# Attention one-hots stored by an earlier sweep and loaded back; distances and turned one-hots made for eight chunks at a time

**Profile.** One profiled execution on the slowest core, in us unless ns is written; L12 is line 12 of the kernel. 1 busy time (PEld: TensorE's weight loads), 2 busy tenths in 40 slices (PEclk: granted clock), 3 DMA queues, 4 the chain that ended last, 5 costly groups with the idle time before them and its releaser, 6 DMA issues.

```text
span 8176.8 us, 105324 instructions
## 1 busy us (share of the span) xinstructions
PE 6633.6 (81%) x25836; PEld 3915.1 (48%) x25975; DVE 5041.4 (62%) x17293; ACT 2535.1 (31%) x8212; POOL 5140.6 (63%) x5401
## 2 busy tenths in 40 slices
PE   8987888879888887888888887748888878888881
PEld 5554555534444444444443333325555456666660
DVE  7876666644344444444444444456777688888888
ACT  4760111112111111111110000002223278888886
POOL 4776777700377776777767777737777655555550
PEclk9998888889899998999995566659999989999995
DMA  1003333343455555455563333343333433333331
GB/s 55 3 21 95 105 105 105 104 96 124 138 157 157 157 158 126 146 157 157 158 142 105 105 105 105 105 95 109 111 111 111 92 83 81 81 82 82 81 76 63
DMA packets 456714, 869.26 MB, mean 106 GB/s; under 512 B 102615, under 2 KB 295100, under 8 KB 455998
## 3 DMA queue, kind: packets, MB, share of 16 engines
q0 software_dynamic: 252160, 659.72, 31.2%
q1 hardware_dynamic: 97342, 100.02, 3.7%
q10 hardware_dynamic: 106624, 102.79, 3.6%
HBM read 686.00 MB, written 176.14 MB: 105 GB/s over the span
## 4 chain that ended last, share of the span: by engine, by line
PE 45%; DMA 14%; issue 11%; POOL 10%; DVE 10%; ACT 9%; DVEq 0%; SPq 0%; ACTq 0%; POOLq 0%
PE ps L1005 18%; DMA g<-rel_d,edges 11%; POOL g L650 8%; PE ps L1216 4%; PE ps L1183 4%; ACT AY L914 3%; ACT g L914 3%; PE ps L1355 2%; POOL slots_d L636 2%; DMA g<-rows_d,edges 2%; PE ps L1364 2%; DVE AY L1644 2%; PE ps L1053 2%; ACT AY L677 1%; ACT AY L890 1%
## 5 line engine op out<-in xcount | busy, mean ns | idle before, releaser
L1644 DVE TENSOR_TENSOR AY<-AY,ps 128x256 f32 (+1 forms) x4160 | 1751.3, 421 | 2365.8 <-PE ps L1005 2341.6
L650 POOL DMA_INDIRECT g<-rel_d,edges x2496 | 2369.9, 949 | 1318.6 <-DMA rel_d<-g 489.3
L1005 PE MATMUL ps<-g,rows 128*128 128x256 f32 (+1 forms) x4160 | 1521.3, 470 | 567.6 <-DVE oh L1627 178.0
L1005 PE MATMUL ps<-g,oh 128*128 128x256 f32 (+1 forms) x4160 | 1529.0, 475 | 325.2 <-issue 111.2
L1005 PEld LDWEIGHTS ps<-g,rows 128*128 128x128 f32 x4160 | 773.5, 217 | 1321.8 <-DVE oh L1627 606.3
L1005 PEld LDWEIGHTS ps<-g,oh 128*128 128x128 f32 x4160 | 808.8, 222 | 952.7 <-issue 454.2
L650 POOL DMA_INDIRECT g<-rows_d,edges x832 | 799.0, 960 | 359.8 <-issue 135.0
L650 POOL DMA_INDIRECT g<-in_x,edges x832 | 790.9, 951 | 282.8 <-PE ps L1005 159.8
L1216 PE MATMUL ps<-AY,turned 128*128 128x512 f32 x1568 | 760.4, 609 | 0.9 <-ACT turned L677 0.9
L677 ACT ACTIVATE wt<-ps 128x512 f32<-128x512 f32 (+1 forms) x448 | 250.1, 559 | 1535.7 <-PE ps L1216 1511.8
L1627 DVE TENSOR_SCALAR oh<-col,edges 128x128 f32<-128x128 f32 x2080 | 624.0, 301 | 50.0 <-issue 49.9
(11 more groups left out here) (389 smaller groups left out, 9483.1 us busy)
## 6 DMA issues: line engine op xcount, KB each, us to landing
rel_d<-wt ACTq DMA_DIRECT2D x392, 256.0 KB, 2.4
rel_d<-g SPq DMA_DIRECT2D x49, 1024.0 KB, 4.5
g<-rel_d,edges POOLq DMA_INDIRECT x2496, 2.8
g<-in_x,edges POOLq DMA_INDIRECT x832, 2.8
g<-rows_d,edges POOLq DMA_INDIRECT x832, 2.8
g<-att_d,edges POOLq DMA_INDIRECT x416
AY<-att_d,edges POOLq DMA_INDIRECT x416
att_d<-AY SPq DMA_DIRECT2D x49, 133.0 KB, 2.3
```

Of the source, the lines that this page charges most:

```text
L650: pool.indirect_dma_start(out=g[:, j, 0:width], out_offset=None, in_=table, in_offset=bass.IndirectOffsetOnAxis(ap=edges[:, word, c:c + 1] ...
L1005: pe.matmul(sum_slot(order, j), one_hot_at(j % OHS), g[:, j, 0:width], start=True, stop=True).then_inc(s_mm, 1)
L1644: dve.tensor_tensor(tile_at(A, t, width), tile_at(A, t, width), sum_slot(order, j), ALU.add)\
```

**Timings so far.**

| What | Value |
|---|---|
| Median of 3 runs | 8159.64 us (8158.23 to 8167.77) |
| Profiled execution, its own time | 8178.62 us |
| Span of that execution | 8176.8 us |
| Busy over the span | PE 81%, VectorE (DVE) 62%, GpSimd (POOL) 63%, ScalarE (ACT) 31% |
| Third relation sweep, 4600 to 5300 us | PE 555.78, DVE 321.76, ACT 0.00, POOL 529.63 us busy; 560 gathers; granted PE clock 0.64; 105 GB/s |
| Attention, 6600 to 7800 us | PE 1027.56, DVE 1053.63, ACT 1022.15, POOL 673.62 us busy; granted PE clock 0.97; 82 GB/s |

**Computes.**

```python
def gat_layer(x, src, dst, W, att_src, att_dst, bias):
    h = (x @ W).reshape(n, H, F)                      # H = 4, F = 64
    a_src = jnp.sum(h * att_src[None], axis=-1)
    a_dst = jnp.sum(h * att_dst[None], axis=-1)
    e = jax.nn.leaky_relu(a_src[src] + a_dst[dst], 0.2)
    m = jax.ops.segment_max(e, dst, num_segments=n)
    ex = jnp.exp(e - m[dst])
    denom = jax.ops.segment_sum(ex, dst, num_segments=n)
    alpha = ex / (denom[dst] + 1e-16)
    msg = h[src] * alpha[..., None]
    out = jax.ops.segment_sum(msg, dst, num_segments=n)
    return out.reshape(n, H * F) + bias
# before it, three times, with per-relation products xr:
    agg = jax.ops.segment_sum(xr[edge_type, src], dst, num_segments=n)
    x = jax.nn.relu(agg + x @ W_root[l] + bias[l])
```

**Modification.** In the third relation sweep each half of the ring of one-hots (four chunks, 256 KB) is stored to device memory (`marks_d`) once it is made; attention loads eight one-hots (512 KB) per group into `ohb` instead of building them on VectorE. The lanes of all edges are turned once, before the third sweep, into rows in device memory (`lanes_d`); in attention a DMA spreads 1,024 of them over all 128 partitions per group (512 KB in all). ScalarE makes from them the distances of eight chunks in one instruction, and from these, by `Relu(1 - x)`, the eight turned one-hots; the transposes on TensorE and their eviction go. The distance is now the moving operand of its product and the diagonal the weights. The distances' products rotate over four PSUM banks, which were two; the two that held the transposes are free. The loading DMAs are issued by SyncE.

```diff
 NGR = NCH // GR
 GBUF = 4
 OHR = 3 * GR
-MISSES = 8
+BLOCKS = -(-NCH // P)
+SP_BANKS = (0, 1, 4, 5)
 PARTS = 3
-OH_LEAD, MISS_LEAD = 3, 2
 EX_AT, SC_LAG, MM_LAG, ADD_LAG = 3, 4, 6, 7
 NPH = 8
 
...
+        marks_d = dram("marks_d", [NGR, P, GR * P])
+        lanes_d = dram("lanes_d", [NCH, P])
...
         stage = sb("stage", [P, 2, D])
         turned = sb("turned", [P, 2, D])
...
         assert o3 <= 2 * nb2 * D
+        lanes = wt[:, :, :, :].rearrange("p (b w) k d -> p b (w k d)", b=2)
...
         o3 += OHR * P
-        ohT = Y[:, o3:o3 + GR * P].rearrange("p (s e) -> p s e", s=GR)
-        o3 += GR * P
+        ohT = rflat[:, 0:GR * P].rearrange("p (s e) -> p s e", s=GR)
         g_more = Y[:, o3:o3 + (GBUF - 2) * GR * W4].rearrange("p (s d) -> p s d", d=W4)
         o3 += (GBUF - 2) * GR * W4
-        miss = Y[:, o3:o3 + MISSES * P // 2].bitcast(BF16).rearrange("p (s n) -> p s n", s=MISSES)
-        o3 += MISSES * P // 2
+        miss = Y[:, o3:o3 + GR * P].bitcast(BF16).rearrange("p (s n) -> p s n", s=2)
+        o3 += GR * P
         kr = GR * PARTS * H
         spread_t = Y[0:kr, o3:o3 + P].bitcast(BF16).rearrange("p (s e) -> p s e", s=2)
         o3 += P
...
             return oh[:, k, :] if k < OHS // 2 else rows0[:, (k - OHS // 2) // 2, (k % 2) * P:(k % 2 + 1) * P]
+
+        def ring_half(h):
+            return rflat[:, 0:4 * P] if h else oflat
...
 
+            for n in range(NCH // 4):
+                sp.wait_ge(s_oh, NCH * L1 + 4 * (n + 1))
+                sp.dma_start(marks_d[n // 2, :, 4 * P * (n % 2):4 * P * (n % 2 + 1)], ring_half(n % 2))\
+                    .then_inc(s_marks_moved[n % 2], 16)
+
             sp.wait_ge(s_x, 2)
             sp.dma_start(node_rows(rows_d), X[:, :, :]).then_inc(s_table, 16)
             for k, n in enumerate(["L2_gnn_w_ih", "L2_gnn_w_hh"]):
...
                     .then_inc(s_att_out, 16)
+
+            def lanes_in(k):
+                if k > 1:
+                    sp.wait_ge(s_miss, k - 1)
+                sp.dma_start(lanes[:, k % 2, :], all_rows(lanes_d[GR * k:GR * (k + 1), :].rearrange("c e -> (c e)")))\
+                    .then_inc(s_lane_in[k % 2], 16)
+
+            def marks_in(k):
+                n = OHR // GR
+                if k >= n:
+                    sp.wait_ge(s_mm3, GR * (k - n + 1))
+                sp.dma_start(ohb[:, GR * (k % n):GR * (k % n + 1), :].rearrange("p s n -> p (s n)"), marks_d[k])\
+                    .then_inc(s_marks_moved[k % n], 16)
+
+            sp.wait_ge(s_lane_out, 16 * (2 if NCH % P else 1))
+            for b in range(2):
+                sp.wait_ge(s_marks_moved[b], 16 * (NCH // 8))
+            sp.wait_ge(s_att_row, NT)
+            lanes_in(0)
+            lanes_in(1)
+            for k in range(NGR):
+                marks_in(k)
+                if k + 2 < NGR:
+                    lanes_in(k + 2)
             sp.wait_ge(s_add3, NCH)
             rows = node_rows(att_d)
             for b in range(TI):
...
                     rel_tile(v)
+
+            act.wait_ge(s_lane_turn, 1)
+            for q in range(4):
+                act.wait_ge(s_quarter_out[q], 16 * (1 + NT * (L1 - 1)))
+            copy(lane_rows[:, 0:4 * P], ps[:, 4, :])
+            copy(lane_rows[:, 4 * P:BLOCKS * P], ps[:, 5, 0:(BLOCKS - 4) * P]).then_inc(s_lane_row, 1)
+            act.wait_ge(s_lane_row, 1)
+            whole = NCH // P
+            act.dma_start(lanes_d[0:whole * P, :].rearrange("(b c) e -> c b e", c=P),
+                          lane_rows[:, 0:whole * P].rearrange("c (b e) -> c b e", e=P)).then_inc(s_lane_out, 16)
+            if NCH % P:
+                act.dma_start(lanes_d[whole * P:NCH, :], lane_rows[0:NCH % P, whole * P:BLOCKS * P]).then_inc(s_lane_out, 16)
             root(mv[:, :, 1])
 
             for k in range(2):
...
 
             act.wait_ge(s_att_row, NT)
 
-            def misses(c):
-                if c >= MISSES:
-                    act.wait_ge(s_spread, c - MISSES + 1)
-                act.activation(miss[:, c % MISSES, :], col[:, :], ACT.Abs, bias=edges_f[:, 2, c:c + 1], scale=-1.0)\
-                    .then_inc(s_miss, 1)
-
-            def turned_marks(k, half):
-                act.wait_ge(s_oht, 2 * k + half + 1)
+            def misses(k):
+                act.wait_ge(s_lane_in[k % 2], 16 * (k // 2 + 1))
+                if k > 1:
+                    act.wait_ge(s_spread, GR * (k - 1))
+                act.activation(miss[:, k % 2, :], lanes[:, k % 2, :], ACT.Abs, bias=prow, scale=-1.0).then_inc(s_miss, 1)
+
+            def turned_marks(k):
+                act.wait_ge(s_miss, k + 1)
                 if k:
                     act.wait_ge(s_dm, k)
-                n = GR // 2
-                copy(ohT[:, n * half:n * (half + 1), :].rearrange("p s e -> p (s e)"), ps[:, 4 + half, :])\
-                    .then_inc(s_ohts, 1)
+                act.activation(ohT[:, :, :].rearrange("p s e -> p (s e)"), miss[:, k % 2, :], ACT.Relu, bias=ones[:, 0:1],
+                               scale=-1.0).then_inc(s_oht, 1)
 
             def logit_parts(k):
-                act.wait_ge(s_gg[k % GBUF], 16 * GR * (k // GBUF + 1))
+                act.wait_ge(s_g[k % GBUF], 16 * (CI * 5 + GR * (k // GBUF + 1)))
...
                 for j in range(GR):
                     c = GR * i + j
-                    if c + MISS_LEAD < NCH:
-                        misses(c + MISS_LEAD)
+                    if j == 1 and i + 1 < NGR:
+                        misses(i + 1)
                     if j == EX_AT and 0 <= k < NGR:
...
                         act.wait_ge(s_f, k + 1)
                         act.activation(f_x[:, 0:H], f_e[:, 0:H], ACT.Exp).then_inc(s_fx, 1)
                     if j == 5 and i < NGR:
-                        turned_marks(i, 0)
+                        turned_marks(i)
                     if 0 <= c - GR - SC_LAG < NCH:
                         weigh(c - GR - SC_LAG)
                     if j == 5 and i + 1 < NGR:
                         logit_parts(i + 1)
                     if j == GR - 1 and i + 1 < NGR:
                         logit_rows(i + 1)
-                if i < NGR:
-                    turned_marks(i, 1)
             act.wait_ge(s_f, NGR + 1)
             act.activation(ex_l, t_l, ACT.Exp).then_inc(s_fx, 1)
 
...
                 pe.wait_ge(s_evac[ph], 1 + NT)
+            pe.wait_ge(s_quarter, 2 + 4 * NT * (L1 - 1))
+            for b in range(BLOCKS):
+                n = min(P, NCH - P * b)
+                ins = pe.transpose(ps[0:n, 4 + b // 4, b % 4 * P:(b % 4 + 1) * P], edges_f[:, 2, P * b:P * b + n], ident[:, :])
+            ins.then_inc(s_lane_turn, 1)
             sums(L1, D)
             pe.wait_ge(s_add, U + NCH * (1 + L1))
+            pe.wait_ge(s_lane_row, 1)
 
 
             pe.wait_ge(s_w2, 96)
...
 
             def spread(c):
                 k, j = c // GR, c % GR
-                half, n = j // (GR // 2), GR // 2
-                pe.wait_ge(s_ohb, c + 1)
-                if k and j % n == 0:
-                    pe.wait_ge(s_ohts, 2 * (k - 1) + half + 1)
-                ins = pe.transpose(ps[:, 4 + half, j % n * P:(j % n + 1) * P], ohb[:, c % OHR, :], ident[:, :])
-                if j % n == n - 1:
-                    ins.then_inc(s_oht, 1)
                 if j == 0:
+                    pe.wait_ge(s_miss, k + 1)
                     pe.wait_ge(s_ltc, k + 1)
-                pe.wait_ge(s_miss, c + 1)
-                if c > 1:
-                    pe.wait_ge(s_red, c - 1)
-                o = ps[:, c % 2, :]
-                pe.matmul(o, miss[:, c % MISSES, :], big_ident[:, :, :].rearrange("p h e -> p (h e)"), start=True, stop=False,
-                          skip_group_check=True)
+                n = len(SP_BANKS)
+                if c >= n:
+                    pe.wait_ge(s_red, c - n + 1)
+                o = ps[:, SP_BANKS[c % n], :]
+                pe.matmul(o.rearrange("p (h e) -> p h e", h=H), big_ident[:, :],
+                          miss[:, k % 2, P * j:P * (j + 1)].rearrange("p (o e) -> p o e", o=1).broadcast_to([P, H, P]),
+                          start=True, stop=False, skip_group_check=True)
                 for h in range(H):
                     at = H * j + h
                     ins = pe.matmul(o[:, h * P:(h + 1) * P], pick[:, at:at + 1].broadcast_to([kr, P]), spread_t[:, k % 2, :],
@@ -1347,7 +1393,7 @@
                 ins.then_inc(s_spread, 1)
 
             def own_logits(k, buckets):
-                pe.wait_ge(s_ohts, 2 * (k + 1))
+                pe.wait_ge(s_oht, k + 1)
                 pe.wait_ge(s_maxed, GR * (k + 1))
                 if k:
                     pe.wait_ge(s_l0, k)
...
             def weighed(c):
+                k, n = c // GR, OHR // GR
+                if c % GR == 0:
+                    pe.wait_ge(s_marks_moved[k % n], marks_out[k % n] + 16 * (k // n + 1))
                 pe.wait_ge(s_wr_act, c + 1)
                 if c > 1:
                     pe.wait_ge(s_add3, c - 1)
...
```

(39 more changed lines are left out.)

**Forecast.** VectorE was taken to bound the attention loop before and after: 1.8 us saved on each of 104 groups, 187 us, less 15 us, so 8159.64 - 172 gives 7988 us, range 7930 to 8070.

**Outcome.** The edit saved 1.4% of the run time.

The changed kernel takes 8046.48 us (median of 4 runs, 8046.14 to 8049.98) against 8160.11 us before: 113.6 us less, a ratio of 0.986 with a 95% interval of 0.9843 to 0.9877. The forecast was 7988 us, 172 us less, with a range of 7930 to 8070.

A forecast was written before the change was run, and what follows sets the result against it.

The forecast's parts named there:

- VectorE sets the pace before the change, and 1.6 us a group go from it: Attention loop: TensorE and ScalarE wait for VectorE once a group of 13.39 us; eight one-hots of 0.20 us go.
- VectorE still limits afterwards, so that its 1.6 us come off whole: Attention loop after the change: VectorE remains the limit, at 13.39 - 1.6 = 11.8 us a group.
- four banks for the distances shorten its waits for TensorE by 0.2 us a group more: Attention loop: four banks instead of two cut VectorE's waits on TensorE by some 0.2 us, to 11.6 us a group.
- the expected 1.8: Attention loop: total saving of 1.8 us a group, over 104 groups 187 us.
- the 0.52 us wait at the end of a group: Attention loop before the change: VectorE's shown wait on TensorE, 0.52 us a group, which four distance banks should shorten.
- TensorE and ScalarE are relieved and don't bind: Attention, per group: ScalarE loses 4.3 us and gains 2.3 us; TensorE loses eight transposes of 0.28 us; VectorE still limits.
- The added traffic costs nothing: Attention: 1 MB more a group, about 180 GB/s; third sweep: stores land in 2.4 us, with five chunks before rewriting.
- The rival, that the stores hold up the sweep's one-hots: Third sweep: 1.5 us lost on each of 208 stores would give 8300 us; chance of slower 0.06.
- 15 us for the turning of the lanes and a slower start: Turning of the lanes and start of attention: 15 us taken off the loop's saving of 187 us.

**Why the direction was right and the gain too large.**

**The main cause.** The kernel became faster by 113.6 us (8160.1 to 8046.5 us), and most of this comes from VectorE no longer building the one-hots in the attention loop. With only the stores and loads of the one-hots added to the old kernel it took 8074.7 us against 8162.95 us, 88 us less. The second part, the distances and turned one-hots made by eight, takes some 28 us more off on top of that. Put into the old kernel by itself it left the time at 8156.5 us, which can't be told from no change.

The second part is not without effect there, and the traces point to the clock as what hides it. Among the groups of 6600 to 7700 us that ran at a granted TensorE clock of 1.00 the median is 13.39 us before, 13.05 us with the second part alone, 12.60 us with the loads alone and 12.28 us with both. So at equal clock the second part takes 0.32 to 0.34 us off a group, with the loads or without them, and the loads 0.77 to 0.79 us. But with the second part alone only 29 of 81 groups ran at 1.00, before 53 of 79, and the slower ones were longer. No run held the clock, so that it alone took the gain back is not shown. Where the second part's 0.3 us come from is open in part: VectorE's waits for TensorE were 74.0 + 61.7 us in 1,100 us, over 86.3 groups, with the loads alone, 1.57 us a group, and 1.38 us with both, which is 0.19 us. Which piece of the second part does it, the transposes or ScalarE's passes, was not run by itself.

**VectorE sets the pace before the change, and 1.6 us a group go from it: right.** In one group each, VectorE was busy for 11.94 us before and 10.35 us after, 1.59 us less. The one-hot's 180.1 us of 1,100 us are gone from the trace, and what stayed did not become longer (reduction 688 and 687 ns, addition 418 and 416 ns). The loop's mean group before was 13.62 us; the 13.39 us of the forecast is a group at full clock.

**VectorE still limits afterwards, so that its 1.6 us come off whole, and four banks for the distances shorten its waits for TensorE by 0.2 us a group more: wrong, and this is the step that failed.** VectorE's waits for TensorE grew, and the banks did nothing. In 1,100 us, 80.8 groups before and 88.2 after, the waits were 44.6 us for the logits of the targets and 30.4 us for distances, 75.0 us together, and then 64.0 + 57.9 = 121.9 us: 0.93 and 1.38 us a group, 0.45 us more where 0.2 us less was forecast. So 1.6 - 0.45 = 1.15 us a group remained of the expected 1.8, and the loop's mean fell by just that, from 13.62 to 12.475 us.

**What the step overlooked.** The distances and the weighted products stand in one list on TensorE, and the products kept two PSUM banks. A product may start only when the addition two chunks earlier has emptied its bank, and the distances of the next chunk stand behind that product. So TensorE can't get further ahead of VectorE than the products allow, however many banks the distances have. With the distances' banks cut to two again the kernel took 8050.3 us, against 8046.5 us, with the same waits (64.3 + 56.0 us): the added banks had done nothing. With the same six banks split three and three it took 7942.7 us, 104 us less, and a group 11.45 us; the products' waits for additions fell from 130.9 to 5.1 us of 1,100 us. The Trainium skill, page "PSUM — Partial Sum Buffer", section "Engine vs sequencer instructions", states that matrix products start and complete in program order. The trace agrees: the distances at 7014.92 us started only after the product at 7014.40, which had waited 0.20 us for VectorE.

Was it seen in the profile of before? Partly. There the products already waited 89.5 us for additions, 112 times, and 52.5 us for ScalarE's weighing. The forecast read only the 0.52 us wait at the end of a group and gave it to the distances' banks without asking which wait in TensorE's list came ahead of them. That wait is for the logits of the targets; for distances VectorE waited only 30.4 us, 0.38 us a group. After the change the products hardly waited for ScalarE (under 1 us), and the additions became the releaser 288 times.

**TensorE and ScalarE are relieved and don't bind: right, with two qualifications.** ScalarE's two wide passes of 1.14 and 1.13 us lie just under the 1.16 us that was forecast. The relief is about half of what the durations gave: between one group before and one after, both at a clock of 1.00, ScalarE's busy time fell from 11.59 to 10.37 us, 1.2 us where 4.3 - 2.3 = 2.0 us was forecast, and TensorE's from 11.33 to 10.30 us, 1.0 us where eight transposes of 0.28 us are 2.2 us; instructions of one engine overlap, so that in the trace of before a distance of 0.39 us was followed by ScalarE's next instruction 0.29 us after its start, and a transpose of 0.27 us by TensorE's next product after 0.11 us. The Trainium skill, page "ScalarE: Activation LUTs", section "What ACT_TABLE_LOAD costs", gives 280 ns plus 0.833 ns an element for such an instruction with its bias from memory, by which an estimate for 1,024 elements is 1,133 ns; the trace's 1,133 and 1,136 ns agree. TensorE's amount of work doesn't bind, but its order does.

**The added traffic costs nothing: right for the stores, not measured by itself for the loads.** The third sweep made 560 gathers in 700 us both before and after, at 105 and then 158 GB/s, and the 256 KB stores landed in 2.3 us. Attention's sums were cleared at 6543 to 6549 us in the four runs with the stores and at 6547 us in the run that kept the one-hots on VectorE and had none. The rival, that the stores hold up the sweep's one-hots, did not come about. Attention ran at 173 GB/s, and with three product banks faster still at 189 GB/s, so that 173 GB/s was no ceiling.

**15 us for the turning of the lanes and a slower start: too much.** The start of the loop grew by 5.3 us, and the turning of the lanes shows no cost: attention's sums were cleared at 6543 to 6549 us in the four runs with it and at 6545 us in the run that had the stores and loads of the one-hots alone. The 10 us charged too much made up for a part of the failed step.

The sum with measured terms: 1.15 us x 103 groups is 118 us off, 5 us on at the start, so 113 us, beside 113.6 us timed. That the time lies within the forecast range is owed to the width of the range: the failed step alone, 0.65 us a group, is worth 67 us.

**What to carry to other kernels.**

When work is taken off the engine that sets the pace, ask what the engine that feeds it waits for in its own list: here an engine with one ordered list got only as far ahead as the scarcest of its rotating buffers allowed, and more buffers for another product in that list gave nothing. Count the waits by releaser and by number before and after: the wait that went from 112 to 288 times was the new limit, though each was only 0.45 us long on average. Freed buffers belong where the producer waits, here the products and not the distances. And before a change is called worthless from its time alone, compare stretches at equal granted clock.

**What was not expected of the hardware.**

TensorE ran at a lower granted clock where it was left with less work behind a slow VectorE. In the run that kept the one-hots on VectorE and made the distances and turned one-hots by eight, it had 5928 matrix products in 6600 to 7700 us, against 6418 before, and a mean clock of 0.92, against 0.97. That shows in its groups: 29 of 81 ran at 1.00, with a median of 13.05 us, 17 below 0.84, with a median of 14.32 us, and the rest between. Two neighbouring groups of that run (a stretch and its length, then busy us and instructions of PE, PEld, DVE, ACT and POOL, granted clock, share of the DMA engines, GB/s):

```profile
6586.40:6600.70 14.30, 13.05 (x74) 8.95 (x75) 12.09 (x45) 10.57 (x38) 9.09 (x10) 0.80 0.51 150
6600.70:6613.80 13.10, 10.62 (x74) 7.41 (x74) 11.97 (x46) 10.37 (x38) 7.62 (x8) 1.00 0.43 115
```

The longer one had a clock of 0.80, a mixture of the levels 1.2 and 2.4 GHz, the shorter one 1.00, and the same 74 products kept TensorE busy for 13.05 and 10.62 us. With three banks each for the distances and the products, where TensorE was busy for 975.65 of 1,100 us with 7058 products, the mean was 0.99. That the lesser work made the clock fall, and that the clock alone made these groups longer, was not tried.
